# Reordered scan layers and a feed-forward rounding spread over three engines, in a four-stage hybrid kernel

## What was changed

In the scan stage: z of the first pair moves in the bank order and on TensorE from sub-step 1 to sub-step 8 (its reader on ScalarE from 3 to 10); `add_states` is cut into halves spread over sub-steps 3 to 7, so that one half stands behind bt and one behind dt; ScalarE copies bt before instead of behind the decays issued in sub-step 4; the weights of the next layer are issued behind the diagonal transfers of the pair instead of ahead of them. In the front, the rounding of the feed-forward weights moves behind the first softplus on VectorE and ScalarE, and on GpSimd ahead of the second diagonals. In the feed-forward stages, rounding of h was two VectorE passes, (step + c + value) and (value - c - step). Now ScalarE adds c to the step, VectorE adds the sum to the value, and GpSimd subtracts it again. Rounding of x and of the weights is as it was.

```diff
         if n < 0:
             use("xi0", 0), use("xi1", 0), use("conv0", 0), use("conv1", 0)
             use("xp", 0), use("bt0", 0), use("bt1", 0), use("dt0", 0), use("dt1", 0), use("dut0", 0), use("dut1", 0)
-            use("z0", 0), use("z1", 0)
             return
         use("xp", n + 1), use("bt0", n + 1), use("bt1", n + 1), use("dt0", n + 1), use("dt1", n + 1)
+        if n == 0:
+            use("z0", 0), use("z1", 0)
         use("out", n - 1)
         if n == NPAIR - 1:
             use("gate", n), use("up", n), use("down", n)
...
                         c_store(n + 1)
                         c_landed(n + 1)
                         c_spread(n + 1, 0)
-                        if n % PAIRS == 0 and lay(n) + 1 < DEPTH:
-                            if n:
-                                ring.wait_filled(sp, "out", n - 1)
-                            weights(lay(n) + 1)
                     for g in range(1, SG):
                         diagonals(4 * n + 2 + g)
                         if g == 1:
                             b_store(n + 1)
                         if n + 1 < NPAIR:
                             c_spread(n + 1, g)
+                    if n % PAIRS == 0 and lay(n) + 1 < DEPTH:
+                        if n:
+                            ring.wait_filled(sp, "out", n - 1)
+                        weights(lay(n) + 1)
 
             @block.tensor
             def _(t):
...
                         inject(n * SUBS + k + 2)
                         if n == 0 and k == 0:
                             conv(1, range(CONV))
-                        if n == 0 and k == 1:
-                            z(0, 0)
-                            z(0, 1)
                         if k == 0 and n:
                             add_states(H - 2)
                         if k == 1 and n:
                             add_states(H - 1, [0])
                         if k == 2 and more:
                             xp(n + 1)
-                        if k == 2 and n:
-                            add_states(H - 1, [1])
                         if k == 3 and more:
                             bt(n + 1)
+                        if k == 3 and n:
+                            add_states(H - 1, [1])
                         if k == 4:
                             if more:
                                 dt(n + 1)
                             skip(n)
-                        if k in (5, 6, 7):
-                            add_states(H + k - 5)
+                            add_states(H, [0])
+                        if k == 5:
+                            add_states(H, [1])
+                            add_states(H + 1, [0])
+                        if k == 6:
+                            add_states(H + 1, [1])
+                            add_states(H + 2, [0])
+                        if k == 7:
+                            add_states(H + 2, [1])
                         if k == 8 and n:
                             out(n - 1)
+                        if k == 8 and n == 0:
+                            z(0, 0)
+                            z(0, 1)
                         if k == 9 and more:
                             z(n + 1, 0)
                             z(n + 1, 1)
...
                 a.wait_ge(s_mask, 1)
                 read_xp(0)
                 read_bt(0)
+                first_softplus(0)
                 ffn_weights.quant.scalar_step(a, 0)
-                first_softplus(0)
                 first_softplus(1)
                 decays(0)
                 read_dut(0, 0)
...
                     more = n + 1 < NPAIR
                     for k in range(SUBS):
                         if k == 3 and more:
-                            if n == 0:
-                                read_z(0)
                             read_xp(n + 1)
+                        if k == 4 and more:
+                            read_bt(n + 1)
+                        if k == 10 and n == 0:
+                            read_z(0)
                         if k == 10 and n and not last_layer(n - 1):
                             read_out(n - 1)
                         if k == 11 and more:
...
                             if n:
                                 silu_gate(n)
                             nc.scalar.preload_act_table_set(EXP_LOG)
-                        if k == 4 and more:
-                            read_bt(n + 1)
                         if k == 5 and more:
                             magnitude(n + 1, 0)
                             magnitude(n + 1, 1)
...
                 first_copy(3)
                 ffn_weights.quant.vector_exponent(v, 0)
                 first_diagonals()
+                softplus(0, 0)
+                first_times_u(0)
+                second_pad()
+                softplus(0, 1)
+                first_times_u(1)
                 ffn_weights.quant.vector_round(v, 0)
-                for e in range(2):
-                    softplus(0, e)
-                    first_times_u(e)
-                second_pad()
                 for n in range(NPAIR):
                     for k in range(SUBS):
                         K = n * SUBS + k
...
                 nc.gpsimd.memset(zeros[:, :], 0.0).then_inc(s_zero, 1)
                 layer_weights(0)
                 ffn_weights.pool_normal(p)
+                ffn_weights.pool_dequant(p)
                 second_diagonals()
-                ffn_weights.pool_dequant(p)
                 for n in range(NPAIR):
                     for k in range(SUBS):
                         products(n * SUBS + k)
...
         self.s_step = core.sem(f"{core.stage}_{tag}_step")
         self.s_round = core.steps(f"{core.stage}_{tag}_rounds", "shifted rounded")
         self.s_dequant = core.sem(f"{core.stage}_{tag}_dequantised")
+        self.s_offset = core.sem(f"{core.stage}_{tag}_offset")
+        self.s_shifted, self.s_rounded = core.sem(f"{core.stage}_{tag}_shifted"), core.sem(f"{core.stage}_{tag}_rounded")
 
     def blocked(self, ap):
         return ap.rearrange("p (b k) -> p b k", k=BLK)
...
         i = c % self.depth
         v.wait_ge(self.s_normal, c + 1)
         if c >= self.depth:
-            self.s_round.wait(v, "rounded", c - self.depth)
+            v.wait_ge(self.s_dequant, c - self.depth + 1)
         self.core.nc.vector.tensor_scalar(self.step[:, i, :].bitcast(U32), self.value[:, i, :].bitcast(U32), EXP_BITS, None,
                                           ALU.bitwise_and).then_inc(self.s_exponent, 1)
 
...
         a.wait_ge(self.s_exponent, c + 1)
         self.core.nc.scalar.activation(self.step[:, i, :], self.step[:, i, :], ACT.Relu, bias=self.core.minus_step[:, :],
                                        scale=HALF_STEP).then_inc(self.s_step, 1)
+
+    def scalar_offset(self, a, c):
+        step = self.step[:, c % self.depth, :]
+        a.wait_ge(self.s_step, c + 1)
+        self.core.nc.scalar.activation(step, step, ACT.Identity, bias=self.core.plus_step[:, :]).then_inc(self.s_offset, 1)
+
+    def vector_shift(self, v, c):
+        value, step = self.value[:, c % self.depth, :], self.step[:, c % self.depth, :]
+        v.wait_ge(self.s_offset, c + 1)
+        self.core.nc.vector.tensor_tensor(value, value, step, ALU.add).then_inc(self.s_shifted, 1)
+
+    def pool_unshift(self, p, c):
+        value, step = self.value[:, c % self.depth, :], self.step[:, c % self.depth, :]
+        p.wait_ge(self.s_shifted, c + 1)
+        self.core.nc.gpsimd.tensor_tensor(value, value, step, ALU.subtract).then_inc(self.s_rounded, 1)
+
+    def pool_scaled(self, p, dst, c):
+        p.wait_ge(self.s_rounded, c + 1)
+        self.core.nc.gpsimd.tensor_tensor(dst, self.blocked(self.value[:, c % self.depth, :]), self.spread(self.scale[:, c % self.depth, :]),
+                                          ALU.mult).then_inc(self.s_dequant, 1)
 
     def vector_round(self, v, c):
         nc, i = self.core.nc, c % self.depth
...
         hq = sb("hq", [P, 2, HCOLS])
         hqT = sb("hqT", [P, 2, FTILES, 2 * P])
         core.minus_step = sb("minus_step", [P, 1])
+        core.plus_step = sb("plus_step", [P, 1])
 
         s_set = core.sem(f"{tag}_constants_set")
         s_stats, s_mom, s_log, s_rstd, s_norm = (core.sem(f"{tag}_{n}") for n in ("stats", "moments", "logvar", "rstd", "normed"))
...
                     nc.vector.tensor_tensor(at, at, down_bank, ALU.add).then_inc(s_add, 1)
 
                 nc.vector.memset(core.minus_step[:, :], -HALF_STEP).then_inc(s_set, 1)
+                nc.vector.memset(core.plus_step[:, :], HALF_STEP).then_inc(s_set, 1)
                 moments(0)
                 moments(1)
                 normalise(0)
...
                     if k in (0, 2):
                         qx.vector_exponent(v, k // 2 + 2)
                     if 2 <= k <= HSTEPS + 1:
-                        qh.vector_round(v, k - 2)
+                        qh.vector_shift(v, k - 2)
                     if k in (1, 3):
                         qx.vector_round(v, k // 2 + 2)
```

(8 more changed lines are left out.)

## The program it belongs to

```python
def _mamba_layer(x, in_w, cw, cb, xp_w, dtw, dtb, A_log, D, ow):
    xi, z = jnp.split(jnp.einsum('bld,ed->ble', x, in_w), 2, axis=-1)
    xc = silu(causal_depthwise_conv(xi, cw) + cb)              # 4 taps
    dt, Bm, Cm = jnp.split(jnp.einsum('bld,ed->ble', xc, xp_w), [8, 24], axis=-1)
    delta = softplus(jnp.einsum('blr,dr->bld', dt, dtw) + dtb)
    h = exp(delta * -exp(A_log)) * h + (delta * xc) * Bm       # per time step
    y = einsum('bds,bs->bd', h, Cm) + xc * D                   # 16 states
    return jnp.einsum('bld,od->blo', y * silu(z), ow)

def fp4_quant_dequant(x):                                      # blocks of 16
    scale = jnp.maximum(jnp.max(jnp.abs(xb), -1, keepdims=True) / 6.0, 1e-12)
    q = _GRID[jnp.searchsorted(_MID, jnp.abs(xb / scale))] * jnp.sign(xb) * scale

def _L0_ffn_ref(x, w_gate, w_up, w_down):                      # 128 -> 352 -> 128
    h = silu(fp4_linear(x, w_gate)) * fp4_linear(x, w_up)
    return fp4_linear(h, w_down)                               # fp4 of both sides
...
x = x + four_mamba_layers(_layernorm(x))
x = x + _L0_ffn_ref(_layernorm(x), ...)
x = x + attention(_layernorm(x), ...)
x = x + _L0_ffn_ref(_layernorm(x), ...)
```

## The kernel as it stood

| | us |
|---|---|
| median of 3 runs | 1125.86 |
| lowest and highest | 1118.41, 1128.45 |
| the profiled execution's own time | 1122.01 |
| its span in the trace | 1120.3 |
| busy: TensorE, VectorE, ScalarE, GpSimd | 980.6, 918.3, 755.2, 761.1 |
| mean granted TensorE clock | 0.933 |

### One profiled run, no edit

How to read it: one execution, slowest core, us unless ns; L and a number is a source line. 1 busy time by engine, 2 the same in 40 slices (tenths; PEclk the granted TensorE clock), 3 DMA queues, 4 the chain that set the end, 5 groups by cost and what they waited for, 6 DMA issues and landing times. The chain is left out here.

```text
span 1120.3 us, 29741 instructions
## 1 busy us (share of the span) xinstructions
PE 980.6 (88%) x11909; PEld 594.6 (53%) x11909; DVE 918.3 (82%) x1750; ACT 755.2 (67%) x1653; POOL 761.1 (68%) x426
## 2 busy tenths in 40 slices
PE   5799999998999998999999999985576999997575
PEld 2355555555555554555555555653354566664254
DVE  7788898886988987889888889897995766664995
ACT  5779898786887886879888788782342355554342
POOL 2588998977899897799987989895353223221342
PEclk9899999988999998999998999999798999998787
DMA  6643444425444434444344443521730111000001
GB/s 193 246 147 123 160 131 165 143 79 181 135 153 134 156 133 121 165 134 157 131 153 135 152 136 123 162 80 40 159 82 1 20 20 20 2 2 1 0 1 38
DMA packets 69208, 120.88 MB, mean 108 GB/s; under 512 B 40008, under 2 KB 51088, under 8 KB 60048
## 3 DMA queue, kind: packets, MB, share of 16 engines
q1 hardware_dynamic: 69072, 118.98, 34.2%
HBM read 111.10 MB, written 6.29 MB: 105 GB/s over the span
## 5 line engine op out<-in xcount | busy, mean ns | idle before, releaser
L890 DVE TENSOR_TENSOR_SCAN hid<-decay,acc 128x256 f32<-128x256 f32 x1024 | 609.9, 665 | 88.6 <-PE acc L538 88.5
L984 POOL TENSOR_TENSOR prod<-hid,c_rep 128x1024 f32<-128x1024 f32 x256 | 599.9, 2369 | 100.5 <-PE ring L566 53.6
L757 ACT ACTIVATE decay<-delta,a_neg 128x255 f32<-128x255 f32 x1024 | 429.3, 499 | 63.8 <-DVE hid L890 62.6
L538 PE MATMUL acc<-b_diag,du_t 64*64 64x256 f32 x4096 | 283.6, 394 | 17.8 <-DMA b_diag<-diag_rows 8.7
L566 PE MATMUL ring<-prod,ident 64*64 64x256 f32 x4096 | 259.7, 387 | 2.2 <-POOL prod L984 2.2
L538 PEld LDWEIGHTS acc<-b_diag,du_t 64*64 64x64 f32 x4096 | 156.3, 138 | 133.1 <-issue 64.7
L566 PEld LDWEIGHTS ring<-prod,ident 64*64 64x64 f32 x4096 | 156.4, 138 | 88.0 <-issue 27.5
L1814 POOL TENSOR_SCALAR_AFFINE_SELECT att_probs<-att_probs 128x512 f32<-128x512 f32 x64 | 40.8, 637 | 110.7 <-ACT att_probs L1859 110.7
L1859 ACT ACTIVATE att_probs<-acc 128x384 f32<-128x384 f32 x128 | 55.8, 488 | 55.5 <-PE acc L1609 55.5
L443 PE MATMUL ring<-xpad,diag_cw 64*64 64x512 f32 x512 | 60.4, 588 | 0.4 <-ACT xpad L669 0.4
L1607 PE MATMUL acc<-att_qk 17*128 17x256 f32 x256 | 53.6, 426 | 0.5 <-ACT att_probs L1859 0.4
(11 more groups left out here) (178 smaller groups left out, 1302.9 us busy)
## 6 DMA issues: line engine op xcount, KB each, us to landing
c_rep<-c_rows SPq DMA_DIRECT2D x64, 1024.0 KB, 4.7
b_diag<-diag_rows SPq DMA_DIRECT2D x62, 512.0 KB, 3.9
diag_rows<-zeros SPq DMA_DIRECT2D x2, 2048.0 KB, 12.6
att_qk<-in_pos_q SPq DMA_DIRECT2D x4, 768.0 KB
att_qk<-in_pos_k SPq DMA_DIRECT2D x4, 768.0 KB
att_qk<-att_dense SPq DMA_DIRECT2D x24, 64.0 KB
resid<-in_x SPq DMA_DIRECT2D x4, 256.0 KB, 3.4
c_rows<-bc SPq DMA_DIRECT2D x64, 8.0 KB, 1.5
```

Of the source, the lines that this page charges most:

```text
L538: last = nc.tensor.matmul(inj[m * HALF:(m + 1) * HALF, K % 2, at:at + HALF * SG], du_t[rows, n % 2, e, chans:chans + HALF], b_diag[rows, K ...
L757: last = nc.scalar.activation(decay[:, K % DECAYS, s, 1:], delta[:, n % 2, h, e * SEQ + 1:(e + 1) * SEQ], ACT.Exp, scale=a_neg[:, lay(n) % ...
L890: last = nc.vector.tensor_tensor_scan(hid[:, K % HIDS, s, :], decay[:, K % DECAYS, s, :], rows[:, s, :], 0.0, ALU.mult, ALU.add)
L984: nc.gpsimd.tensor_tensor(prod[:, K // 2 % PRODS, h], hid[:, K % HIDS, :, :], c_rep[:, g, :, at], ALU.mult).then_inc(s_prod, 1)
```

## Forecast, written ahead of the run

TensorE's order of work was taken to pace the scans, VectorE the feed-forward steps. Scans 36 us, front 5 us and feed-forward 2 us summed to 43 us gained, so 1083 us, range 1064 to 1104.

## On the chip

Faster: a run takes 3.7% less time than it did.

The kernel after takes 1082.63 us (1080.98 to 1084.62, 4 runs) where the kernel before takes 1125.71 us: a ratio of 0.9628, interval 0.9578 to 0.9678, faster. The profiled execution has a span of 1079.2 us. Gating is VectorE's product of y with the gate at the end of each pair of sequences.

| stage | before, us | after, us | difference |
|---|---|---|---|
| to the first gating (front and first pair) | 96.4 | 89.3 | -7.1 |
| 15 pairs of sequences, gating to gating | 676.9 | 632.7 | -44.2 |
| last gating to the end of the scans | 3.4 | 3.4 | 0 |
| first feed-forward stage | 81.2 | 85.5 | +4.4 |
| attention | 173.7 | 175.7 | +2.1 |

What follows compares the result with a forecast made beforehand.

Steps and rivals of the forecast that it cites:

- 2 us were to be gained: Both feed-forward stages: a step paced by VectorE at about 5.7 us comes out near 5.5 us, gaining 2 us over both.
- The waits for b_t and the diagonals: Scans: TensorE idles 17.5 us behind the b_t copy, 8.7 us behind diagonal transfers at two layer starts; both go, 26 us.
- the clock loss: Scans: TensorE's clock averages 0.96; 4% of some 700 us is 28 us, and about half, 14 us, comes back.
- VectorE takes back 4 us: Scans: VectorE's own work, about 40 us a pair, is then close, so 4 us are taken off, leaving 36 us.
- Half a state sum between the thin products: Scans: one of three changes expected together to remove both waits, 26 us, and half the clock loss, 14 us.
- The front gains about 5 us: Front: weight rounding leaves the path to the first injection; two 1.3 us passes and first-pair waits, about 5 us.
- the cycle through ScalarE: Feed-forward step: VectorE loses a 0.89 us pass, ScalarE gains 0.88 us before the next SiLU, GpSimd near 1.4; cycle near 5.5 us.

## Looking back

### Why the prediction was right in the time, and wrong in two terms

The forecast was 1083 us, faster; 1082.63 us was measured. The direction and its main cause were right. That the number agrees so closely is luck: the pairs of the scans gave 8.2 us more than forecast, the feed-forward stages lost 8.2 us where 2 us were to be gained, and the two errors cancelled.

- *The waits for b_t and the diagonals go.* Right. The main cause of the gain is that TensorE, whose order of work paces the scans, no longer stands idle in nearly every pair behind ScalarE's small copy of b_t, which has to empty a PSUM bank before TensorE can write its next product there. With that copy alone moved ahead of four decays, the kernel of before took 1084.18 us instead of 1122.58. Issuing the next layer's weights behind the diagonals, alone, gave 13.4 us. Together these are 51.8 us; the kernel after with only the feed-forward rounding put back gave 1122.58 - 1071.11 = 51.5 us. Each of these gains is known to some 6 us, so nothing that the times could resolve is left for the other changes of the scans.
- *The waits are worth 26 us of idle time, about half of the clock loss comes back, 14 us, and VectorE takes back 4 us: 36 us.* The pairs gave 44.2 us, and the clock is the term that was mis-sized. TensorE's busy time in 15 pairs fell by 23.1 us, and with the waits gone the granted clock is 1.00 in 13 of the 15 pairs. The idle time fell by 21.1 us, 5.1 us less than the two waits held; of this, TensorE's waits for VectorE's scans, which grew from 7.5 to 11.8 us, are the larger part, so the 4 us taken back were about right. TensorE stays the bound: 42.40 of 42.90 us busy in a pair, VectorE 40.07.
- *Half a state sum between the thin products (operands of 16 and 9 rows) helps.* Not so: with the sums put back where they were, a pair took 42.68 us at a clock of 1.00, against 42.88 us with the halves.
- *The front gains about 5 us, because the weight rounding leaves its path.* Open. The traces differ by 7.1 us (96.4 and 89.3 us to the first gating), but three further executions with the same front reached the first gating at 89.4 to 93.6 us, and two with the old order of the weight rounding, each with one change of the scans, at 92.4 and 93.5 us.
- *A feed-forward step keeps about 5.5 us, by the cycle through ScalarE.* This is the step that failed: it took 6.43 us against 5.69 before. The forecast counted VectorE's add at its own length and let GpSimd's passes run beside it. In the trace, the add takes 2.07 us because it waits for GpSimd's division, GpSimd's subtraction needs the result of the add, its scaling follows, and the block scale, which the next division needs, waits for that scaling (1.12 us, against 0.70 before and 0.19 alone). With GpSimd's subtraction left out the step fell to 5.5 us and the block scale to 0.19 us; with ScalarE's second pass issued behind the SiLUs it stayed at 6.43 us. With the old rounding back, the kernel took 1071.11 us, so the split rounding costs some 8 us (by the feed-forward stages of the traces) to 11 us (by the medians) and is a loss hidden in a faster kernel.
- The change also took out a wait by which the kernel before held GpSimd's division back until VectorE's two passes were done. Where the old code did not apply that wait, at the end of the stage, VectorE's first rounding pass, too, took 2.07 us instead of 0.88. No run kept the wait together with the split rounding, so how the loss divides between the two is not shown.
- The Trainium skill, "SBUF — State Buffer", section "Who interferes with whom", says that VectorE and GpSimd share one pair of ports under an exclusive lock, which a VectorE instruction with two SBUF inputs needs against a GpSimd instruction that reads SBUF. The add (both operands in SBUF, 2.07 us) agrees, and so do the products with a PSUM operand (0.52 us beside GpSimd's passes). That the passes take turns is shown; that the lock is the reason is read from the times at which they end, as no run moved an operand out of SBUF.

The 2.1 us that attention lost are not explained by the change: the same code took 173.7 us at a clock of 0.96 before and 175.7 at 0.95 after, and in three further executions 173.7, 179.8 and 180.4 us at 0.95, 0.92 and 0.91.

### What to carry to other kernels

On an engine that paces a loop, look for short waits on a small copy that stands behind bulk work in another engine's queue: a copy of 0.26 us issued four activations earlier was worth 38 us, 20 us of it through the TensorE clock (busy time in 15 pairs 641.8 to 621.6 us). Before moving an elementwise pass from VectorE to GpSimd, look in the trace for VectorE instructions that get longer while a GpSimd pass runs. Here an add with both operands in SBUF (0.88 to 2.07 us) and a small scale computation from SBUF (0.19 to 1.12 us) did; products with an operand in PSUM and a reduction did not. Where such passes also feed each other, they form one chain whose times add up, and the waiting is counted as busy time. A wait that looks superfluous may be what keeps two passes apart. When several changes go in together, time them apart: here one of them gave back between a sixth and a fifth of what the others won.

### What was not expected of the hardware

Waits of TensorE as short as 1.2 us were followed by a lower clock: the products next but one ran 16 in 1.95 us instead of 1.04. It did not happen each time: some pairs with the same wait kept 1.00 and took 43.4 us instead of 45.1. VectorE's busy time in a steady feed-forward step rose from 5.52 of 5.69 us to 6.29 of 6.43 us although it had one pass less to do.
